# A gated MLP on TensorE: the turned hidden rows exchanged between partition quadrants directly, without DRAM

## The chip, the cores and the metric

One core of one Trainium2 chip. The program runs alone on it. The metric is the time of one execution on the device, in microseconds. Three executions of the kernel before took 663.47, 663.62 and 664.98 us (median 663.62).

## The reference

Input x has 32 samples of 128 rows and 512 columns, float32. Two layers follow, each added onto its input:

```python
out = einsum('btc,oc->bto', x, W_base) + b_base
h = einsum('btc,erc->bter', x, As)
x = x + out + 2.0 * einsum('bter,eor,be->bto', h, Bs, cond)      # layer 0, 8 x 16 low-rank columns
expert = argmax(cond, axis=-1)                                   # one of 8 experts per sample
up = einsum('bsd,bhd->bsh', x, W_up[expert]) + b_up[expert]      # 512 -> 1024
gate = einsum('bsd,bhd->bsh', x, W_gate[expert]) + b_gate[expert]
hidden = silu(up) * gate
x = x + einsum('bsh,bdh->bsd', hidden, W_down[expert]) + b_down[expert]   # 1024 -> 512
```

## The kernel before, in words

**Layer 0** runs over eight groups of four samples. **Layer 1** runs over the 32 samples in an order sorted by expert, which VectorE has made, so that an expert's weights are loaded once for a run of samples. The change and what follows concern layer 1.

Every product is made of three: each operand is split into a high half (ScalarE copies it to float32r) and a low half (VectorE subtracts), and TensorE multiplies high by high, low by high and high by low (`product`, L1001 to L1005). All matmuls are 128 x 128 on 512 columns.

A step of layer 1 for sample s is, on TensorE (`step`, L1100): four quarters of the up and gate products of sample s (48 matmuls), then the down product of sample s - 2 (24 matmuls). Around it:

- ScalarE (L602): `hidden_high` of sample s - 2 (L537, copies hid_t to hid_hi), `finish` of s - 3 (L564, result out of PSUM), new weights' high halves where the expert changes, silu of both halves, the biases seeded into PSUM (L525), x1's high half.
- VectorE (L942): `seed_down` (L855, residual row plus bias into PSUM), `hidden_low` (L882, hid_t less hid_hi to hid_lo), new weights' low halves, and for both halves of the hidden row `gated` (L865, gate times silu) and `turn_hidden` (L874).
- GpSimd's queue loads the next expert's weights, 12 chunks of 512 KB, each as soon as the buffer it goes into is converted, and the biases. A change of expert is thus a burst of some 6 MB.
- SyncE's queue (L327) issues all other transfers, in the written order.

**The turned rows.** The down product needs the hidden values with the hidden index on the partitions. `turn_hidden` transposes within blocks of 32 x 32, so what it writes to hid_turned (two buffers, for even and odd samples) is right inside a block of 32 partitions (a quadrant), and the blocks themselves still have to change places: block j of quadrant i belongs into quadrant j, place i. Before the change this is done through DRAM: `store_turned_hidden` (L300) writes the 512 KB of hid_turned to hid_dram, and in the next step `load_hidden` (L305) reads it back into hid_t in four transfers of 128 KB, one per quadrant of the destination, each in pieces of 1 KB. hid_t is a single buffer: the load of sample s - 1 waits until hidden_low of sample s - 2 has read it (`hid_lo_ready`).

The order on SyncE's queue in a step s: store the output of s - 3; load hid_t of s - 1; load x1 of s + 2; load resid (the residual rows) of s - 1, once seed_down of s - 2 is done; store hid_turned of s. The last sample's rows go half by half through another DRAM buffer (`store_tail_half`, `load_tail_half`, L314 to L325).

Of the kernel before, what the change touches and what calls it, by code (L numbers as in the profile page):

```python
# [18 lines left out]
F32 = mybir.dt.float32  # L19
# [7 lines left out]
P = 128  # L27
# [43 lines left out]
def program(nc, x_t, cond_row, cond_t, l0_w, l0_b, l1_w, l1_b, out):  # L71
    assert ER == P and S == P and G == 8 and CHUNKS == 12
    x1_dram = nc.dram_tensor("x1_scratch", (B, P, KD * S), F32, kind="Internal").ap()
    hid_dram = nc.dram_tensor("hid_scratch", (2, P, H), F32, kind="Internal").ap()
    tail_dram = nc.dram_tensor("tail_scratch", (2, P, N), F32, kind="Internal").ap()
    nat_dram = nc.dram_tensor("nat_scratch", (B, NQ, QUAD, NQ, P), F32, kind="Internal").ap()

    with ExitStack() as ctx:
# [112 lines left out]
        q_seeded, silu_ready, h_ready = sem("q_seeded"), sem("silu_ready"), sem("h_ready")  # L191
        hid_turn_done, hid_loaded = sem("hid_turn_done"), sem("hid_loaded")
        hid_stored = [sem(f"hid_stored{n}") for n in range(2)]
        tail_stored = [sem(f"tail_stored{n}") for n in range(2)]
# [39 lines left out]
        def _(sp):  # L234
# [64 lines left out]

            def store_turned_hidden(s, n):  # L300

                sp.wait_ge(hid_turn_done, s * 2 + 2)
                sp.dma_start(hid_dram[n], hid_turned[n][:, :]).then_inc(hid_stored[n], 16)

            def load_hidden(s, n, into, used):  # L305

                if used:
                    sp.wait_ge(hid_lo_ready, s)
                sp.wait_ge(hid_stored[n], (s - n) * 8 + 16)
                quads = hid_dram[n].rearrange("(i b) (j m) -> j b i m", i=NQ, j=NQ)  # L310
                for j in range(NQ):
                    sp.dma_start(into[j * QUAD:(j + 1) * QUAD, :].rearrange("b (i m) -> b i m", i=NQ), quads[j]).then_inc(hid_loaded, 16)

# [12 lines left out]

            def step(s, n, start=None, ahead_ends=False, last=False):  # L327
                if start is None or start >= 3:
                    store(s - 3, 1 - n)
                if start != 0:  # L330
                    load_hidden(s - 1, 1 - n, hid_t, start != 1)
                if not ahead_ends and start != 0:

                    sp.wait_ge(x1_lo_ready, s + 1)
                    load_x1(s + 2, n)
                if start is None or start > 1:

                    sp.wait_ge(d_seeded, s - 1)
                    load_resid(s - 1)
                if not last:  # L340
                    store_turned_hidden(s, n)
                if start == 0:
                    sp.wait_ge(nat_stored, 16 * NQ * G)
                    load_resid(0)
# [14 lines left out]
            step(B - 2, 0, ahead_ends=True)  # L359
            step(B - 1, 1, ahead_ends=True, last=True)  # L360
            store_tail_half(0)
# [84 lines left out]
        def _(act):  # L446
# [90 lines left out]
            def hidden_high(s):  # L537

                act.wait_ge(hid_loaded, s * 16 * NQ + 16 * NQ)
                act.wait_ge(down_used, s * DN)  # L540
                nc.scalar.activation(hid_hi[:, :].rearrange("p (k i a) -> p i k a", k=KH, i=NQ),  # L541
                                     hid_t[:, :].rearrange("p (i k a) -> p i k a", k=KH, i=NQ), ACT.Copy).then_inc(hid_hi_ready, 1)

            def tail_hidden_high():

                act.wait_ge(hid_loaded, (B - 2) * 16 * NQ + 16 * NQ)
                act.wait_ge(early_ready, B * EARLY)
# [123 lines left out]
        def _(dve):  # L671
# [202 lines left out]
            def turn_hidden(s, n, half, first=False):  # L874

                dve.wait_ge(h_ready, s * 2 + (half + 1))
                if half == 0 and not first:
                    dve.wait_ge(hid_stored[n], (s - n) * 8)
                nc.vector.transpose(hid_turned[n][:, :].rearrange("p (j k a) -> p k j a", j=NQ, k=KH)[:, half * KD:(half + 1) * KD],
# [274 lines left out]
```

## Time and profile before

| | |
|---|---|
| median of 3 runs | 663.62 us |
| the profiled execution's own time | 664.43 us |
| its span | 662.8 us |
| PE busy | 657.7 us, 99% of the span |
| DVE, ACT, POOL busy | 366.4, 299.9, 54.0 us |
| mean granted TensorE clock | 0.999 of full |
| DMA: hid_scratch stores | 31 of 512 KB |
| DMA: hid_scratch loads | 124 of 128 KB, median 3.1 us to landing |

The profile is of one execution. Times in it are us from the span's start. Engines are PE (TensorE), PEld (its weight loads), DVE (VectorE), ACT (ScalarE), POOL (GpSimd); SP is SyncE, and a q behind a name is the engine's sequencer, which issues transfers. q0 is the DMA queue of transfers that POOL issues, q1 that of SP. Matmuls overlap: each row of PE shows 0.39 us, and they start 0.227 us apart.

### The profile page before, as it was taken

Reading aid. Unit: us, or ns where it says so; the run is one execution under the profiler, and the core shown is the slowest. Engines: PE = TensorE matmul, PEld = TensorE weight load, DVE = VectorE, ACT = ScalarE, POOL = GpSimd, SP = SyncE. Lnnn points to the kernel's source line nnn. Section 1 sums busy time; section 2 is a strip of 40 time slices with the busy share of each in tenths; the row PEclk is TensorE's granted clock in tenths of the full one; section 3 lists DMA queues with packets and bytes.
Section 4 is the critical chain, followed back from the end, with each engine's and each line's share of the span. In section 5 each row is a group of like instructions: output and inputs, shape, how many; then the busy total and the mean of one; then the engine's idle time right before and its main releaser. Section 6 shows DMA issues by size and latency. Waiting matters only on the chain.

```text
span 662.8 us, 11233 instructions
## 1 busy us (share of the span) xinstructions
PE 657.7 (99%) x2888; PEld 541.8 (82%) x2888; DVE 366.4 (55%) x507; ACT 299.9 (45%) x436; POOL 54.0 (8%) x109
## 2 busy tenths in 40 slices
PE   9999999999999999999999999999999999999998
PEld 6888888888888888888888888888888887888886
DVE  4878887652357264736334736334748494635634
ACT  5232323322456364636335635335556574536533
POOL 0000000003002100300000300000313030100000
PEclk9999999999999999999999999999999999999999
DMA  8587988748977865886335885336889899743342
GB/s 285 136 250 242 319 263 256 215 129 272 314 238 260 296 190 174 263 280 186 111 111 178 291 271 162 111 111 204 286 269 378 277 356 321 247 163 117 104 120 87
DMA packets 80195, 146.49 MB, mean 221 GB/s; under 512 B 7217, under 2 KB 45362, under 8 KB 78258
## 3 DMA queue, kind: packets, MB, share of 16 engines
q1 hardware_dynamic: 60816, 82.73, 39.6%
q0 software_dynamic: 13888, 54.53, 24.4%
q10 hardware_dynamic: 5474, 9.06, 4.0%
q14 instruction: 14, 0.11, 0.1%
q8 instruction: 3, 0.05, 0.0%
HBM read 104.35 MB, written 41.94 MB: 221 GB/s over the span
## 4 chain that ended last, share of the span: by engine, by line
PE 99%; ACT 0%; POOL 0%; issue 0%; POOLq 0%
PE bank L1003 33%; PE bank L1004 33%; PE bank L1005 33%; PE bank L1059 1%; ACT row L568 0%; POOL warm L379 0%; PE bank L1023 0%; PE bank L1019 0%; PE bank L1021 0%; POOL one L378 0%; POOLq L1148 0%
## 5 line engine op out<-in xcount | busy, mean ns | idle before, releaser
L525 ACT ACTIVATE bank<-bias 128x512 f32 (+1 forms) x128 | 76.6, 600 | 98.8 <-DVE hidden L872 74.6
L1004 PE MATMUL bank<-w_lo,x_split_even 128*128 128x512 f32 x256 | 99.6, 389 | 0.0
L1003 PE MATMUL bank<-w_hi,x_split_even 128*128 128x512 f32 x256 | 99.6, 389 | 0.0
L1005 PE MATMUL bank<-w_hi,x_split_even 128*128 128x512 f32 x256 | 99.6, 389 | 0.0
L1003 PE MATMUL bank<-w_hi,x_split_odd 128*128 128x512 f32 x256 | 99.6, 389 | 0.0
L1004 PE MATMUL bank<-w_lo,x_split_odd 128*128 128x512 f32 x256 | 99.6, 389 | 0.0
L1005 PE MATMUL bank<-w_hi,x_split_odd 128*128 128x512 f32 x256 | 99.6, 389 | 0.0
L1003 PE MATMUL bank<-w_hi,hid_split 128*128 128x512 f32 x240 | 93.5, 389 | 0.2 <-DVE hid_split L886 0.2
L1004 PE MATMUL bank<-w_lo,hid_split 128*128 128x512 f32 x240 | 93.4, 389 | 0.0
L1005 PE MATMUL bank<-w_hi,hid_split 128*128 128x512 f32 x240 | 93.4, 389 | 0.0
L541 ACT ACTIVATE hid_split<-late 128x1024 fp32r<-128x1024 f32 x30 | 31.8, 1062 | 132.1 <-PE bank L1005 73.7
L872 DVE TENSOR_TENSOR hidden<-bank,early 128x512 f32<-128x512 f32 x64 | 44.0, 688 | 78.0 <-PE bank L1005 78.0
L860 DVE TENSOR_TENSOR bank<-row,bias 128x512 f32<-128x512 f32 x32 | 22.4, 699 | 100.3 <-DMA row<-nat_scratch 60.1
L776 DVE TENSOR_TENSOR w_lo<-raw,w_hi 128x1024 fp32r<-128x1024 f32 x54 | 63.2, 1210 | 17.8 <-ACT w_hi L580 17.3
L1003 PE MATMUL bank<-x_hi,l_hi 128*128 128x512 f32 x159 | 62.0, 390 | 0.0
L1004 PE MATMUL bank<-x_lo,l_hi 128*128 128x512 f32 x159 | 61.9, 389 | 0.0
L1005 PE MATMUL bank<-x_hi,l_lo 128*128 128x512 f32 x159 | 61.9, 389 | 0.0
L886 DVE TENSOR_TENSOR hid_split<-late,hid_split 128x1024 fp32r<-128x1024 f32 x30 | 36.6, 1222 | 36.5 <-ACT hid_split L541 36.4
L1003 PEld LDWEIGHTS bank<-w_hi,x_split_even 128*128 128x128 f32 x256 | 48.0, 188 | 10.0
L1004 PEld LDWEIGHTS bank<-w_lo,x_split_odd 128*128 128x128 f32 x256 | 48.0, 188 | 10.0
L1003 PEld LDWEIGHTS bank<-w_hi,x_split_odd 128*128 128x128 f32 x256 | 48.0, 188 | 10.0
L1004 PEld LDWEIGHTS bank<-w_lo,x_split_even 128*128 128x128 f32 x256 | 48.0, 188 | 10.0
(118 smaller groups left out, 881.1 us busy)
## 6 DMA issues: line engine op xcount, KB each, us to landing
raw<-l_w POOLq DMA_DIRECT2D x42, 512.0 KB, 5.5
raw_late<-l_w POOLq DMA_DIRECT2D x42, 512.0 KB, 9.1
late<-hid_scratch SPq DMA_DIRECT2D x124, 128.0 KB, 3.1
nat_scratch<-turned SPq DMA_DIRECT2D x32, 256.0 KB, 4.8
bias<-l_b POOLq DMA_DIRECT2D x8, 1024.0 KB, 7.1
hid_scratch<-late SPq DMA_DIRECT2D x16, 512.0 KB, 4.0
row<-nat_scratch SPq DMA_DIRECT2D x32, 256.0 KB, 3.1
out<-row SPq DMA_DIRECT2D x32, 256.0 KB, 2.1
```

Source lines behind the costliest of these rows:

```text
L525: nc.scalar.activation(q_ps[q][:, :], bias[:, bass.ds((run % 2) * BIAS + q * N, N)], ACT.Copy).then_inc(q_seeded, 1)
L541: nc.scalar.activation(hid_hi[:, :].rearrange("p (k i a) -> p i k a", k=KH, i=NQ), hid_t[:, :].rearrange("p (i k a) -> p i k a", k=KH, i=N ...
L776: return nc.vector.tensor_tensor(lo, whole, hi.bitcast(F32), ALU.subtract)
L860: nc.vector.tensor_tensor(d_ps[n][:, :].rearrange("t (k i a) -> t k i a", k=KD, i=NQ), resid[:, :].rearrange("t (i k a) -> t k i a", k=KD, ...
L872: nc.vector.tensor_tensor(hidden[:, :], q_ps[2 * half + 1][:, :], act_up[:, :], ALU.mult).then_inc(h_ready, 1)
L886: nc.vector.tensor_tensor(hid_lo[:, :].rearrange(by_quad, k=KH, i=NQ), hid_t[:, :].rearrange("p (i k a) -> p i k a", k=KH, i=NQ), hid_hi[: ...
L1003: nc.tensor.matmul(dst, still_hi, moving_hi, start=first and not onto, stop=False, skip_group_check=onto)
L1004: nc.tensor.matmul(dst, still_hi, moving_lo, start=False, stop=False, skip_group_check=onto)
L1005: return nc.tensor.matmul(dst, still_lo, moving_hi, start=False, stop=last, skip_group_check=onto)
L1059: nc.tensor.matmul(bank[5 + n % 3][:, :], warm[:, 0:P], warm[:, :], start=True, stop=True)
```

## The change

hid_dram, `store_turned_hidden` and `load_hidden` go. `exchange` stands at load_hidden's place in SyncE's order and moves each of the 16 blocks of 32 partitions x 1 KB from hid_turned straight to its place in hid_t. One semaphore, hid_moved, counts them: 16 transfers of 16 are 256 for each sample. Its waits: hidden_low of the sample before has read hid_t, and both halves are turned. ScalarE's `hidden_high` and VectorE's `turn_hidden` wait for hid_moved in place of hid_loaded and hid_stored. The last sample keeps its way through DRAM.

```diff
@@ -71,7 +71,6 @@
 def program(nc, x_t, cond_row, cond_t, l0_w, l0_b, l1_w, l1_b, out):
     assert ER == P and S == P and G == 8 and CHUNKS == 12
     x1_dram = nc.dram_tensor("x1_scratch", (B, P, KD * S), F32, kind="Internal").ap()
-    hid_dram = nc.dram_tensor("hid_scratch", (2, P, H), F32, kind="Internal").ap()
     tail_dram = nc.dram_tensor("tail_scratch", (2, P, N), F32, kind="Internal").ap()
     nat_dram = nc.dram_tensor("nat_scratch", (B, NQ, QUAD, NQ, P), F32, kind="Internal").ap()
 
@@ -189,8 +188,7 @@
         x1_loaded = [sem(f"x1_loaded{n}") for n in range(2)]
         x1_hi_ready, x1_lo_ready = sem("x1_hi_ready"), sem("x1_lo_ready")
         q_seeded, silu_ready, h_ready = sem("q_seeded"), sem("silu_ready"), sem("h_ready")
-        hid_turn_done, hid_loaded = sem("hid_turn_done"), sem("hid_loaded")
-        hid_stored = [sem(f"hid_stored{n}") for n in range(2)]
+        hid_turn_done, hid_moved = sem("hid_turn_done"), sem("hid_moved")
         tail_stored = [sem(f"tail_stored{n}") for n in range(2)]
         tail_loaded = [sem(f"tail_loaded{n}") for n in range(2)]
         hid_hi_ready, hid_lo_ready = sem("hid_hi_ready"), sem("hid_lo_ready")
@@ -297,19 +295,15 @@
                 sp.wait_ge(result_ready, s + 1)
                 sp.dma_start(out[bass.ds(sample, 1)].rearrange("a t d -> t (a d)"), result[n][:, :]).then_inc(stored[n], 16)
 
-            def store_turned_hidden(s, n):
-
-                sp.wait_ge(hid_turn_done, s * 2 + 2)
-                sp.dma_start(hid_dram[n], hid_turned[n][:, :]).then_inc(hid_stored[n], 16)
-
-            def load_hidden(s, n, into, used):
+            def exchange(s, n, used):
 
                 if used:
                     sp.wait_ge(hid_lo_ready, s)
-                sp.wait_ge(hid_stored[n], (s - n) * 8 + 16)
-                quads = hid_dram[n].rearrange("(i b) (j m) -> j b i m", i=NQ, j=NQ)
-                for j in range(NQ):
-                    sp.dma_start(into[j * QUAD:(j + 1) * QUAD, :].rearrange("b (i m) -> b i m", i=NQ), quads[j]).then_inc(hid_loaded, 16)
+                sp.wait_ge(hid_turn_done, s * 2 + 2)
+                for i in range(NQ):
+                    for j in range(NQ):
+                        sp.dma_start(hid_t[j * QUAD:(j + 1) * QUAD, i * QUAD * KH:(i + 1) * QUAD * KH],
+                                     hid_turned[n][i * QUAD:(i + 1) * QUAD, j * QUAD * KH:(j + 1) * QUAD * KH]).then_inc(hid_moved, 16)
 
             def store_tail_half(half):
 
@@ -324,11 +318,11 @@
                 for j in range(NQ):
                     sp.dma_start(last_hid_t[half][j * QUAD:(j + 1) * QUAD, :].rearrange("b (i m) -> b i m", i=NQ), quads[j]).then_inc(tail_loaded[half], 16)
 
-            def step(s, n, start=None, ahead_ends=False, last=False):
+            def step(s, n, start=None, ahead_ends=False):
                 if start is None or start >= 3:
                     store(s - 3, 1 - n)
                 if start != 0:
-                    load_hidden(s - 1, 1 - n, hid_t, start != 1)
+                    exchange(s - 1, 1 - n, start != 1)
                 if not ahead_ends and start != 0:
 
                     sp.wait_ge(x1_lo_ready, s + 1)
@@ -337,8 +331,6 @@
 
                     sp.wait_ge(d_seeded, s - 1)
                     load_resid(s - 1)
-                if not last:
-                    store_turned_hidden(s, n)
                 if start == 0:
                     sp.wait_ge(nat_stored, 16 * NQ * G)
                     load_resid(0)
@@ -357,7 +349,7 @@
                 step(i * 2, 0)
                 step(i * 2 + 1, 1)
             step(B - 2, 0, ahead_ends=True)
-            step(B - 1, 1, ahead_ends=True, last=True)
+            step(B - 1, 1, ahead_ends=True)
             store_tail_half(0)
             sp.wait_ge(x1_lo_ready, B)
             load_tail_half(0)
@@ -536,14 +528,14 @@
 
             def hidden_high(s):
 
-                act.wait_ge(hid_loaded, s * 16 * NQ + 16 * NQ)
+                act.wait_ge(hid_moved, s * 16 * NQ * NQ + 16 * NQ * NQ)
                 act.wait_ge(down_used, s * DN)
                 nc.scalar.activation(hid_hi[:, :].rearrange("p (k i a) -> p i k a", k=KH, i=NQ),
                                      hid_t[:, :].rearrange("p (i k a) -> p i k a", k=KH, i=NQ), ACT.Copy).then_inc(hid_hi_ready, 1)
 
             def tail_hidden_high():
 
-                act.wait_ge(hid_loaded, (B - 2) * 16 * NQ + 16 * NQ)
+                act.wait_ge(hid_moved, (B - 1) * 16 * NQ * NQ)
                 act.wait_ge(early_ready, B * EARLY)
                 nc.scalar.activation(tail_hi[0][:, :].rearrange("p (k i a) -> p i k a", k=KH, i=NQ),
                                      hid_t[:, :].rearrange("p (i k a) -> p i k a", k=KH, i=NQ), ACT.Copy).then_inc(hid_hi_ready, 1)
@@ -875,7 +867,7 @@
 
                 dve.wait_ge(h_ready, s * 2 + (half + 1))
                 if half == 0 and not first:
-                    dve.wait_ge(hid_stored[n], (s - n) * 8)
+                    dve.wait_ge(hid_moved, (s - 1) * 16 * NQ * NQ)
                 nc.vector.transpose(hid_turned[n][:, :].rearrange("p (j k a) -> p k j a", j=NQ, k=KH)[:, half * KD:(half + 1) * KD],
                                     hidden[:, :].rearrange("p (k j b) -> p k j b", k=KD, j=NQ)).then_inc(hid_turn_done, 1)
 
```

## Rows read from the trace of the kernel before

**Rows 1.** The page: TensorE's busy time and granted clock in 40 slices.
```profile
PE 657.7 (99%) x2888; PEld 541.8 (82%) x2888; DVE 366.4 (55%) x507; ACT 299.9 (45%) x436; POOL 54.0 (8%) x109
PEclk9999999999999999999999999999999999999999
```
**Rows 2.** PE's own waits: waiting line, releaser, us in total, times, longest.
```profile
PE bank L1003 <- DVE hid_split L886: 0.2, 1, 0.2
```
**Rows 3.** Timeline of SP's queue, a quiet step: start, us, line, what, count.
```profile
323.98 1.76 SPq L312 DMA_DIRECT2D late<-hid_scratch  x4
...
327.84 0.36 SPq L291 DMA_DIRECT2D row<-nat_scratch  x1
```
**Rows 4.** Lines L312 and L262: one issue, ns min/median/max; L312's landings.
```profile
L312 SPq DMA_DIRECT2D late<-hid_scratch x124: 318/432/1165, 154.2 to 635.9; - x124
...
DMA to landing us min/median/max: 2.5/3.1/11.5
...
L262 SPq DMA_DIRECT2D nat_scratch<-turned x32: 347/970/2071, 26.7 to 147.3; - x32
```
**Rows 5.** Timeline of ACT: hidden_high in a quiet step, [idle before <-releaser].
```profile
305.21 1.06 ACT L541 ACTIVATE hid_split<-late 128x1024 fp32r<-128x1024 f32 x1 [3.87 <-PE bank L1005]
```
**Rows 6.** DMA queues from 548 to 553 us: packets, MB, share of 16 engines.
```profile
q0 software_dynamic: 363, 1.33, 81.1%
q1 hardware_dynamic: 366, 0.34, 22.2%
```
**Rows 7.** Timelines around the first down product: SP, ACT, DVE, PE.
```profile
154.15 1.81 SPq L312 DMA_DIRECT2D late<-hid_scratch  x4
...
166.02 1.06 ACT L541 ACTIVATE hid_split<-late 128x1024 fp32r<-128x1024 f32 x1 [6.26 <-DMA late<-hid_scratch]
...
167.11 1.23 DVE L886 TENSOR_TENSOR hid_split<-late,hid_split 128x1024 fp32r<-128x1024 f32 x1 [5.88 <-ACT hid_split L541]
...
169.02 0.39 PE L1003 MATMUL bank<-w_hi,hid_split 128*128 128x512 f32 x1
```
**Rows 8.** DMA queues from 546.5 to 561 us.
```profile
q0 software_dynamic: 928, 3.34, 65.7%
q1 hardware_dynamic: 1108, 1.79, 34.4%
```
**Rows 9.** Timelines from 528 to 562 us, three bursts close together: PE, ACT, DVE, SP.
```profile
528.05 0.39 PE L1003 MATMUL bank<-w_hi,hid_split 128*128 128x512 f32 x1
...
533.69 1.06 ACT L541 ACTIVATE hid_split<-late 128x1024 fp32r<-128x1024 f32 x1 [0.39 <-PE bank L1005]
...
541.88 4.62 DVE L776 TENSOR_TENSOR w_lo<-raw_late,w_hi 128x1024 fp32r<-128x1024 f32 x4
...
542.28 1.74 SPq L312 DMA_DIRECT2D late<-hid_scratch  x4
...
544.38 0.39 PE L1003 MATMUL bank<-w_hi,hid_split 128*128 128x512 f32 x1
...
546.04 0.36 SPq L291 DMA_DIRECT2D row<-nat_scratch  x1
...
559.01 0.70 DVE L860 TENSOR_TENSOR bank<-row,bias 128x512 f32<-128x512 f32 x1 [8.24 <-DMA row<-nat_scratch]
...
561.09 0.49 PE L1003 MATMUL bank<-w_hi,hid_split 128*128 128x512 f32 x1 [0.23 <-DVE hid_split L886]
```
**Rows 10.** Timelines of the tail: SP, DVE, PE.
```profile
634.54 1.77 SPq L312 DMA_DIRECT2D late<-hid_scratch  x4
...
637.06 0.36 SPq L291 DMA_DIRECT2D row<-nat_scratch  x1
...
645.23 0.70 DVE L860 TENSOR_TENSOR bank<-row,bias 128x512 f32<-128x512 f32 x1 [0.78 <-issue]
...
646.97 4.62 DVE L776 TENSOR_TENSOR w_lo<-raw_late,w_hi 128x1024 fp32r<-128x1024 f32 x4
...
648.34 0.47 PE L1003 MATMUL bank<-w_hi,hid_tail 128*128 128x512 f32 x1
```

## The prediction

> **What bounds the kernel now.** I read the page first, then PE's own waits, then SP's timeline of a quiet step, then the three places where the turned rows come late. TensorE is busy 99% of the span at the upper of its two clock levels, 2.4 GHz (granted clock in tenths 9 or more) [rows 1], and the one wait of its matmuls inside the loops is 0.2 us [rows 2]. A matmul starts every 0.227 us and a step has 72, so a step is 16.3 us (the down products of two successive samples start at 528.05 and 544.38 [rows 9]). 2888 matmuls at 0.227 us are about 655 us of the 662.8. What is left is the first 5 us, the last output and a few tenths. So the kernel can hardly become faster by this change. It can become slower wherever a hidden half reaches hid_hi and hid_lo later than PE starts its down product.
>
> The sum is made against the profiled execution: span 662.8, its own time 664.43, so 1.6 us lie around the span. The median of the runs shown is 663.62, 0.8 below it, and I subtract that at the end. From no change, 0.3% (2.0 us) is about what a measurement of this kernel can tell.
>
> **What is removed.** The 512 KB store per sample (one issue of SP, 128 packets of 4 KB), its landing, and SP's wait for it. In a quiet step all of that is hidden: SP issues the four loads at 323.98, when hidden_low frees hid_t, long after the store has landed. Gain there: 0. In a weight burst the store's packets take DMA time. Below I count that: 0.5 MB at the roughly 400 GB/s of a saturated stretch, about 1.3 us.
>
> **What is added.** Sixteen transfers of 32 KB in place of four of 128 KB, at the same place in SP's order. The four take 1.76 us [rows 3], 0.32 for the first and 0.48 for each further one. No transfer of 32 KB is in the trace. Bounds for one issue: 0.32 (the shortest of L312) and 0.97 (the median of L262, four 256 KB stores in 512-byte pieces) [rows 4]. I take 0.48, because L312 is the nearest row (32 partitions, 1 KB pieces, back to back): 0.32 + 15 x 0.48 = 7.5 us. That is 5.8 us more than before. The loads of x1 and of resid are queued behind these issues on SP and go out 5.8 us later too. The new wait of DVE ahead of turning (hid_moved of two samples earlier) costs nothing: hidden_low of that sample stands ahead of it on DVE and already needed the same data. The new wait for hid_turn_done on SP is over at that point, since the rows were turned in the step before.
>
> **Quiet steps: 0.** Exchange from 323.98 to 331.5, landing 3.1 us after the last issue [rows 4], so 334.6. The next hidden_high starts at 305.21 plus two steps, 337.9 [rows 5]: 3.3 us of cover, and hid_lo has 8 us more before the down product. Resid goes from 327.84 to 333.6, lands at 336.7 and is wanted by seed_down ahead of hidden_low, at 339. x1 is wanted later still. If the cover were gone, the chain hidden_low, exchange, hidden_high, hidden_low would set the step (second rival).
>
> **First down product (about 169 us): +0.7.** The loads are issued at 154.15, hidden_high starts on their landing at 166.02, hidden_low ends at 168.34, and PE starts at 169.02 [rows 7]: 0.7 us of slack, and the first weight burst fills the DMA queues. In such a stretch both queues get equally many packets, 363 and 366 [rows 6], whatever their size. Five us, 16 engines: each queue gets 4.6 packets per us and engine. The loads are 32 data packets and 4 semaphore packets per engine, 36/4.6 = 7.8 us, as seen. The exchange is 32 and 16. If a semaphore packet takes a turn like a data packet, 12 turns more, each behind a 4 KB packet of the other queue (about 0.16 us): +2.0 us at the landing, +1.4 at PE. If it takes none: 0, as the last issue (161.4) plus the 4 us from issue to first service comes out at the same 166. Nothing in the trace separates the two; I take the middle.
>
> The Trainium skill (DMA: Bandwidth & Descriptors, Queues, rings and completion order) says that an engine alternates between queue rows packet by packet, where a packet may hold 9 to 17 descriptors. The trace agrees with the alternation, piece by piece. Were a weight chunk's eight pieces one packet (an estimate by that page: 8 x 0.16 = 1.3 us a turn), sixteen small packets would need some 20 us, and PE would wait up to 10 us at each of seven bursts; the equal counts of rows 6 speak against that.
>
> **Late bursts (500 to 561 us): -0.1.** Here PE already waits: hidden_low of the last of three bursts is late because seed_down ahead of it waits for resid (issued 546.04, used 559.01), and PE starts at 561.09 [rows 9], 0.4 us behind the cadence of the step before (544.38 and 16.3). From 546.5, when the loads' first packets are served, to 561 the DMA engines are full (65.7% and 34.4% [rows 8]). After the change that work of 14.5 us is shorter by the shares of two stores, the one issued ahead (533) and the one inside (551), 1.3 us each, and the 0.25 MB of the output store (0.7 us) stand behind resid: 546.5 + 14.5 - 2.6 - 0.7 = 557.7. So resid lands near 558, seed_down is 1 us earlier than 559.01, and PE's 0.4 us go. What is late next is the exchange itself (48 turns, 9.3 us, 556), still in time. One step earlier the exchange is issued at about 525 to 532.5 and its last pieces meet the burst whose first load POOL issues at 530.5. hidden_high, now at 533.69, may move to 535.5; DVE's conversion of the down weights, 541.88, moves with it, and its first chunk (1.2 us) ends at 544.9 instead of 543.1 against a down product due at 544.38. Ends 0 and +0.6, I take +0.3. Together -0.1. The single bursts have 2 to 3 us between hidden_low and PE (one has hidden_low's end at 296.6 against 299.6) and lose at most 2 of it.
>
> **Tail: +0.5.** The exchange of sample 30 starts at 634.54 and ends at 642.1. Resid follows 0.75 us behind, as now [rows 10]: issued at 642.85, landing 2.7 to 3.1 us later, 645.6 to 645.9. seed_down now starts at 645.23, and behind it on DVE are hid_tail and the first weight conversion (646.97, 1.2 us), on which PE starts at 648.34, already a tenth late. So 0.4 to 0.7 us arrive at PE in full; with the short issue of 0.32, none. The last sample's second half moves 3.4 us, to about 654.7, and is wanted at about 656.9: hidden.
>
> **Sum:** 0 + 0.7 - 0.1 + 0.5 = +1.1. Span 663.9, its time 665.5, median 664.7.
>
> **Rivals.**
> 1. *Turns of the small transfers decide (slower).* Every semaphore packet costs a turn, and pieces between quadrants are served no faster than from DRAM. Place: down product at 169 us, then 544 and the tail. Price +1.4, +0.6 with the 0.4 at 561 kept, +0.7: +2.7, so 666.3. It decides from 0.7 us of later landing of the first exchange; above 2.0 in sum it is slower. For: equal packet counts [rows 6], slack of only 0.7 [rows 7]. Against: the removed store frees 1.3 us.
> 2. *SP's issue becomes the bound (much slower).* The recurrence per step is 16c + 3.1 + 1.06 + 1.23 + 0.3. It passes 16.3 from c = 0.66 us. With c = 0.97 a step would be 21.2, 29 steps, +140 us: about 805. For: L262's 0.97. Against: L262 writes 512 pieces per issue, L312 128, this one 32.
> 3. *All hidden (same).* Short issues, no turn for semaphores: only the 0.4 us of 561 is left to gain, 663.2 to 663.6. Against: the tail's chain.
> 4. *Faster by over 0.3%.* Would need 2.0 us out of PE's order, where 0.4 us are idle.
>
> The Trainium skill (DMA: Bandwidth & Descriptors, Rules for kernel authors) speaks against this change: small transfers are to be joined, and under 64 KB one pays mostly overhead; its fit is 2.0 us and the bytes at 436 GB/s for each. Paid one after another that would be about 33 us an exchange and the second rival's kind of end. Rows 3 and 4 show four issues in 1.76 us that all land after 3.1 in the median, so the fixed part overlaps, and my sum does not pay it sixteen times.
>
> **Chances.** Forecast 0.37, all hidden 0.25, first rival 0.30, second (with milder forms between c = 0.66 and 0.97) 0.06, faster 0.02. Within 0.3%: 0.62. Slower: 0.36. Faster: 0.02. Range 663.0 to 669.0: down to all hidden, up past the first rival with its terms at their ends; the second is left out.
>
> **What would show it.** SP: sixteen issues in about 7.5 us (c about 0.48). ACT: hidden_high near 167 instead of 166, PE's first hid_split matmul near 169.7 instead of 169.02. PE at 561 without its wait, seed_down there near 558. PE at 648.34 moved by half a us against its own order. PE's waits in the loops together under 2 us. Wrong if PE waits in quiet steps (issue or landing mis-sized), if the first exchange lands before 166, or if the waits at 169, 544 and 648 sum to over 2 us.

## The result, and the profile after

The changed kernel takes **751.12 us** (median of 4 runs, 750.06 to 754.0) against 663.63 beside it: ratio 1.132 (95% interval 1.130 to 1.134). The prediction, 664.7 in 663.0 to 669.0, is 86 us too low, and the time lies far outside its range. The profiled execution has a span of 749.6 (its own time 751.22), 86.8 more than before.

The page of the changed kernel, busy time, granted clock in tenths by 40 slices, and the chain that ended last (it answers to [rows 1]; L305 is the exchange, L995 to L997 are the matmuls that were L1003 to L1005):

```profile
span 749.6 us, 11561 instructions
...
PE 680.7 (91%) x2888; PEld 552.8 (74%) x2888; DVE 362.3 (48%) x507; ACT 297.1 (40%) x436; POOL 54.0 (7%) x109
...
PEclk9999999998998999899999899999898989999988
...
SPq L305 39%; DMA row<-nat_scratch 9%; PE bank L995 7%; PE bank L996 7%; PE bank L997 7%; DVE hid_split L878 5%; DMA late<-late_odd 4%; SPq L228 3%; DMA late<-late 1%; SPq L285 1%; DVE w_lo L768 1%; ACT w_hi L572 1%; PE bank L1051 0%; DVEq L917 0%; DVE bank L852 0%
```

The first entry of the chain is the diagnosis: not PE but SP's queue, on one line, L305, which issues the transfers. PE's own waits (releaser, us in total, times, longest) answer to [rows 2], where there was one of 0.2 us:

```profile
PE bank L995 <- DVE w_lo L768: 53.1, 12, 11.1
PE bank L995 <- DVE hid_split L878: 6.9, 3, 5.2
PE bank L995 <- DVE x_split_even L768: 4.0, 5, 0.9
```

They sum to 64.0 us. PE's busy time rose by 23.0 (657.7 to 680.7) with the same 2888 matmuls, mostly since after a long wait they run at the lower clock level for a while (below). 64.0 + 23.0 is the 87 us of the span. Most of the waiting, 52 us, stands in eight places: the first down product (5.2 us of wait), the switches to new weights at about 223, 299, 409, 519, 559 and 600 us (5 to 8 us each), and the tail (11.2). A seventh switch, at 694 us, is the last one and has no loads of further weights behind it: it costs 2.4 us. In quiet steps PE waits about 1 us now and then.

**A quiet step.** SP's timeline (start, us, line, what, count), and ACT's and DVE's with the idle time before and its releaser. They answer to [rows 3]; ACT's line, between them, to [rows 5]:

```profile
343.47 10.03 SPq L305 DMA_DIRECT2D late<-late  x16
354.34 0.34 SPq L285 DMA_DIRECT2D early<-x_scratch  x1
355.50 0.33 SPq L289 DMA_DIRECT2D row<-nat_scratch  x1
...
360.65 10.05 SPq L305 DMA_DIRECT2D late<-late_odd  x16
```
```profile
354.84 1.06 ACT L533 ACTIVATE hid_split<-late 128x1024 fp32r<-128x1024 f32 x1 [2.50 <-DMA late<-late]
```
```profile
358.71 0.70 DVE L852 TENSOR_TENSOR bank<-row,bias 128x512 f32<-128x512 f32 x1 [6.44 <-DMA row<-nat_scratch]
359.32 1.22 DVE L878 TENSOR_TENSOR hid_split<-late,hid_split 128x1024 fp32r<-128x1024 f32 x1
```

Sixteen issues take 10.03 us, not 7.5. From them a ring closes: issues 10.03, then 0.84 to the load of x1, 1.16 to that of resid, 3.21 until seed_down (L852) has its row, 0.61 to hidden_low (L878), which takes 1.22 and frees hid_t, 0.11 to the next exchange. That is 17.18 us from exchange to exchange, and PE's step is 16.3. The exchange itself has landed by 354.84, when hidden_high starts, 3.9 us before seed_down has its row: what is late is resid, which stands behind sixteen issues on SP's queue.

**A switch to new weights.** ACT, DVE and PE in the first one behind the start; the exchange of that step was issued from 208.79 to 218.83:

```profile
223.59 1.06 ACT L533 ACTIVATE hid_split<-late 128x1024 fp32r<-128x1024 f32 x1 [8.97 <-DMA late<-late_odd]
...
225.03 1.05 ACT L572 ACTIVATE w_hi<-raw 128x1024 fp32r<-128x1024 f32 x1
...
226.10 1.23 DVE L768 TENSOR_TENSOR w_lo<-raw,w_hi 128x1024 fp32r<-128x1024 f32 x1 [8.40 <-ACT w_hi L572]
...
227.39 0.80 PE L995 MATMUL bank<-w_hi,x_split_odd 128*128 128x512 f32 x1 [5.16 <-DVE w_lo L768]
```

ACT runs in order. hidden_high (L533) waits 9 us for the exchange, and the high halves of the new weights (L572) stand behind it, though their data are there (no weight load is issued between 159 and 211 us, and those from 211 on are for the next expert). DVE's w_lo waits for them, and PE for w_lo, on the up product of the next sample: a product that has nothing to do with the turned rows.

**The first down product** (SP, ACT, PE; it answers to [rows 7]) and the DMA queues from 168 to 171 us (packets, MB, share; as [rows 6]):

```profile
153.70 11.07 SPq L305 DMA_DIRECT2D late<-late  x16
...
171.64 1.06 ACT L533 ACTIVATE hid_split<-late 128x1024 fp32r<-128x1024 f32 x1 [12.05 <-DMA late<-late]
...
174.20 0.79 PE L995 MATMUL bank<-w_hi,hid_split 128*128 128x512 f32 x1 [5.20 <-DVE hid_split L878]
```
```profile
q0 software_dynamic: 227, 0.84, 78.0%
q1 hardware_dynamic: 229, 0.24, 25.1%
```

The landing moved from 166.0 to 171.6 us, by 5.6, and PE waits 5.2.

**The clock after such a wait.** Stretches of PE (window, length, busy time and matmuls of PE, PEld, DVE, ACT, POOL, granted clock, DMA share, GB/s):

```profile
175.20:180.20 5.00, 5.00 (x13) 3.91 (x12) 2.10 (x4) 1.80 (x4) 0.00 (x0) 0.50 0.20 51
190.00:200.00 10.00, 10.00 (x46) 8.29 (x45) 4.50 (x6) 2.32 (x4) 0.53 (x1) 1.00 0.39 110
```

After the wait of 5.2 us the granted clock is 0.50, the 1.2 GHz level: 13 matmuls in 5 us, where the second stretch has 46 in 10. They start every 0.427 us instead of 0.227, so thirteen cost 13 x 0.200 = 2.6 us on top of the wait. Behind the eight long waits 6 to 14 matmuls start so slowly. By their starts in PE's timeline that is 1.3 to 2.9 us at each place and 18 of the 23 us by which PE's busy time grew.

**The tail** (SP, DVE, PE; it answers to [rows 10]):

```profile
715.98 10.28 SPq L305 DMA_DIRECT2D late<-late  x16
727.06 0.34 SPq L289 DMA_DIRECT2D row<-nat_scratch  x1
...
730.63 0.70 DVE L852 TENSOR_TENSOR bank<-row,bias 128x512 f32<-128x512 f32 x1 [11.76 <-DMA row<-nat_scratch]
...
733.74 0.76 PE L995 MATMUL bank<-w_hi,hid_tail 128*128 128x512 f32 x1 [11.15 <-DVE w_lo L768]
```

### The profile page after: what moved, and what is told of

Read it like the earlier page. It is cut to its first block, busy times and chain, and to the rows that moved or that the text cites. A ratio compares the mean times of both kernels' runs of the same rounds, so it can differ in the third digit from the quotient of the medians.

```text
span 749.6 us, 11561 instructions
## 1 busy us (share of the span) xinstructions
PE 680.7 (91%) x2888; PEld 552.8 (74%) x2888; DVE 362.3 (48%) x507; ACT 297.1 (40%) x436; POOL 54.0 (7%) x109
## 4 chain that ended last, share of the span: by engine, by line
SPq 43%; PE 22%; DMA 15%; issue 9%; DVE 7%; DVEq 2%; ACT 1%; ACTq 1%; POOL 0%; POOLq 0%
SPq L305 39%; DMA row<-nat_scratch 9%; PE bank L995 7%; PE bank L996 7%; PE bank L997 7%; DVE hid_split L878 5%; DMA late<-late_odd 4%; SPq L228 3%; DMA late<-late 1%; SPq L285 1%; DVE w_lo L768 1%; ACT w_hi L572 1%; PE bank L1051 0%; DVEq L917 0%; DVE bank L852 0%
## 5 line engine op out<-in xcount | busy, mean ns | idle before, releaser
L995 PE MATMUL bank<-w_hi,x_split_odd 128*128 128x512 f32 x256 | 106.1, 414 | 35.8 <-DVE w_lo L768 35.8
L852 DVE TENSOR_TENSOR bank<-row,bias 128x512 f32<-128x512 f32 x32 | 22.4, 699 | 237.4 <-DMA row<-nat_scratch 236.6
L533 ACT ACTIVATE hid_split<-late 128x1024 fp32r<-128x1024 f32 x30 | 31.8, 1060 | 224.7 <-DMA late<-late_odd 124.5
L995 PE MATMUL bank<-w_hi,x_split_even 128*128 128x512 f32 x256 | 100.3, 392 | 6.4 <-DVE x_split_even L768 4.0
L995 PE MATMUL bank<-w_hi,hid_split 128*128 128x512 f32 x240 | 95.7, 399 | 10.6 <-DVE hid_split L878 6.9
L996 PE MATMUL bank<-w_lo,x_split_odd 128*128 128x512 f32 x256 | 104.7, 409 | 0.0
L997 PE MATMUL bank<-w_hi,x_split_odd 128*128 128x512 f32 x256 | 104.2, 407 | 0.0
L997 PE MATMUL bank<-w_hi,x_split_even 128*128 128x512 f32 x256 | 99.6, 389 | 0.0
L997 PE MATMUL bank<-w_hi,hid_split 128*128 128x512 f32 x240 | 94.4, 393 | 0.0
L995 PEld LDWEIGHTS bank<-w_hi,x_split_odd 128*128 128x128 f32 x256 | 51.4, 201 | 49.3 <-DVE w_lo L768 38.4
L995 PEld LDWEIGHTS bank<-w_hi,hid_split 128*128 128x128 f32 x240 | 45.7, 190 | 23.5 <-issue 8.8
L995 PEld LDWEIGHTS bank<-w_hi,x_split_even 128*128 128x128 f32 x256 | 48.0, 188 | 18.9 <-issue 6.1
L997 PE MATMUL bank<-x_hi,l_lo 128*128 128x512 f32 x159 | 61.9, 389 | 0.0
L995 PE MATMUL bank<-x_hi,l_hi 128*128 128x512 f32 x159 | 61.9, 389 | 0.0
L997 PEld LDWEIGHTS bank<-w_hi,x_split_odd 128*128 128x128 f32 x256 | 51.1, 200 | 11.3
L996 PEld LDWEIGHTS bank<-w_lo,x_split_odd 128*128 128x128 f32 x256 | 51.4, 201 | 10.9
L997 PEld LDWEIGHTS bank<-w_hi,x_split_even 128*128 128x128 f32 x256 | 48.1, 188 | 10.1
```

The costliest lines, as they stand in the source:

```text
L852: nc.vector.tensor_tensor(d_ps[n][:, :].rearrange("t (k i a) -> t k i a", k=KD, i=NQ), resid[:, :].rearrange("t (i k a) -> t k i a", k=KD, ...
L995: nc.tensor.matmul(dst, still_hi, moving_hi, start=first and not onto, stop=False, skip_group_check=onto)
L996: nc.tensor.matmul(dst, still_hi, moving_lo, start=False, stop=False, skip_group_check=onto)
L997: return nc.tensor.matmul(dst, still_lo, moving_hi, start=False, stop=last, skip_group_check=onto)
```

## Experiments

Three questions were open: what an issue costs and on what that depends; whether the ring through resid is the whole loss (theory 1) or the places where weights arrive cost by themselves (theory 2); and for the latter, whether it is the order of the work, with ACT's conversions behind the exchange (2a), or contention of the DMA engines (2b). What exactly a theory number stands for is said in each expectation. Kernels are changes of the one after unless "before" is said.

### The price of an issue

Groups of transfers are added behind the last work of the kernel before, each group back to back on SP and waited for:

```
+ every = [(i, j) for i in range(NQ) for j in range(NQ)]
+ group([(block(hid_t, j, i), block(hid_turned[0], i, j)) for i, j in every])   # across quadrants
+ group([(block(hid_t, i, j), block(hid_turned[0], i, j)) for i, j in every])   # within a quadrant
+ group([(hid_t[:, q * C:(q + 1) * C], hid_turned[0][:, q * C:(q + 1) * C]) for q in range(NQ)])
...                            # to DRAM, from DRAM, DRAM to DRAM, 256-byte pieces, 16 partitions
+ group(... for j in range(NQ)])                                                # four of 32 x 4 KB
```

> The kernel before, with nine groups of transfers issued back to back from SP after the last output is stored, each group waited for; the output is untouched. In order: sixteen blocks of 32 partitions x 1 KB between quadrants (the exchange), sixteen within their quadrant, four of 128 partitions x 1 KB SBUF to SBUF, sixteen 32 x 1 KB SBUF to DRAM, sixteen DRAM to SBUF, sixteen DRAM to DRAM, sixteen 32 x 256 B between quadrants, sixteen 16 x 1 KB between quadrants, four 32 x 4 KB between quadrants. Theory A (both ends in SBUF make the issue longer): groups 1, 2, 3, 7, 8, 9 take about 0.63 us per issue, groups 4 to 6 about 0.48 or less. Theory B (crossing quadrants does): group 2 falls to about 0.48, group 1 stays at 0.63. Theory C (the issue grows with pieces or bytes): 7 and 8 are shorter than 1, and 3 and 9 longer. Span about 663 plus some 60 us of probes.

Measured, SP's timeline, the groups in the order above:

```profile
662.71 10.17 SPq L384 DMA_DIRECT2D late<-late  x16
...
674.16 10.04 SPq L384 DMA_DIRECT2D late<-late  x16
...
685.53 2.47 SPq L384 DMA_DIRECT2D late<-late  x4
...
689.52 7.31 SPq L384 DMA_DIRECT2D probe_scratch<-late  x16
...
697.99 7.26 SPq L384 DMA_DIRECT2D late<-probe_scratch  x16
...
706.57 10.04 SPq L384 DMA_DIRECT2D probe_scratch<-probe_scratch  x16
...
718.15 10.04 SPq L384 DMA_DIRECT2D late<-late  x16
...
729.37 9.99 SPq L384 DMA_DIRECT2D late<-late  x16
...
740.58 2.42 SPq L384 DMA_DIRECT2D late<-late  x4
```

Back-to-back issues are 0.464 us apart where one side is DRAM and the other SBUF, and 0.633 us apart where both sides are the same kind of memory, DRAM to DRAM too. Where both sides are SBUF, quadrants, pieces, bytes and partitions don't matter in what was tried (16 to 128 pieces an issue): halved partitions, 256-byte pieces or 128 partitions give the same. Between SBUF and DRAM the probe has only this one shape, and the 0.464 is not the price of every such transfer: L262 of [rows 4] also goes from SBUF to DRAM, in 512 pieces an issue, and takes 0.97. On what that depends was not tested. The theory that SBUF to SBUF as such is dear was half right, since DRAM to DRAM, expected at 0.48 at most, costs the same 0.633; the two that made it hang on pieces or on the crossing fell. The forecast took its 0.48 from the nearest row in size, a load from DRAM; the property that counts was the kind of memory at both ends.

### Resid ahead of the exchange (theory 1)

```
                 if start != 0:
                     ...
+                if start is None or start > 1:
+                    sp.wait_ge(d_seeded, s - 1)
+                    load_resid(s - 1)
                     exchange(s - 1, 1 - n, start != 1)
```
(and the same three lines taken away behind the exchange)

> The changed kernel, with the load of the residual rows ahead of the sixteen transfers in SyncE's order instead of behind them. Theory 1 (the ring hidden_low, sixteen issues, x1 load, resid load, its landing 3.0, seed_down, hidden_low sets the step, 17.2 us): the ring is now 10.0 issue + 2 landing + 1.06 + 1.23 + 0.3 = 14.6 us, under 16.3, so quiet steps are back at PE's cadence; what is left is late exchanges in the seven bursts, at most 10 us in all: 664 to 675, ratio to before 1.00 to 1.02. Theory 2 (the small transfers are served too slowly in weight bursts, the order on SP does not matter): stays above 720. Theory 3 (sixteen issues alone overload SP's queue): stays above 720 too, and SP shows no idle time.

717.53 us, ratio 1.081 (1.079 to 1.084), below the 720 of the theories by which the order on SP does not matter, and far above theory 1. SP's timeline, then PE's waits:

```profile
332.52 10.03 SPq L305 DMA_DIRECT2D late<-late  x16
...
347.35 10.05 SPq L305 DMA_DIRECT2D late<-late_odd  x16
```
```profile
PE bank L995 <- DVE w_lo L768: 32.2, 7, 8.0
PE bank L995 <- DVE hid_split L878: 4.3, 1, 4.3
```

The ring came out as expected, 14.8 us where 14.6 was foretold and below PE's 16.3, and the time did not: 717 where 664 to 675 was expected. So the resid ring is a real part, 33.6 us of 87, and theory 1 as the whole story fell: waits for w_lo of up to 8 us stay where new weights arrive.

The same edit on the kernel before, as a possible gain:

> The kernel before with resid loaded ahead of the hidden rows. The prediction read that PE's one wait (0.4 us at 561) hangs on resid's landing: it should go, 0.0 to 0.5 us faster, too little to be told from no change by the medians; the trace tells.

664.61 us against 664.61, ratio 1.001 (0.9995 to 1.0026). PE's wait for hid_split of [rows 9] is gone, and another has come:

```profile
PE bank L1003 <- DVE x_split_even L776: 0.8, 1, 0.8
```

No difference, and no version found beats the kernel before.

### Fewer issues

The exchange leaves transfers out behind the first sample, here four of sixteen:

```
+LEFT_OUT = ((0, 0), (1, 1), (2, 2), (3, 3))
...
+                        if used and (i, j) in LEFT_OUT:
+                            continue
```

> The changed kernel with twelve of the sixteen transfers: the four blocks that stay in their quadrant are left out after the first sample, so part of the result is computed from old rows. The issues then take 12 x 0.63 = 7.6 us, what the prediction had for sixteen. Theory 1: ring 17.2 - 2.5 = 14.7 us, quiet steps at PE's cadence, bursts recovered from within a few steps: 664 to 675. If the prediction was wrong in more than the cost of an issue, it stays well above that, 690 or more. Theory 2 (service in bursts decides): 48 turns become 36, about a quarter of the loss goes: 725 to 735.

> As the kernel with twelve, but with fourteen transfers (two blocks left out after the first sample, so part of the result is computed from old rows). Theory 1: ring 17.2 - 1.27 = 15.9 us, just under PE's 16.3: quiet steps at PE's cadence, but only 0.4 us of slack per step against the bursts, so most of the bursts' part of the loss stays: 690 to 725. Theory 2: an eighth of the loss goes, 740.

Twelve: 683.31 us, 1.029 (1.026 to 1.032), between the 664 to 675 of theory 1 and the 690 or more that stood for a prediction wrong in more than the cost of an issue. Fourteen: 710.39, 1.069 (1.066 to 1.071), inside 690 to 725. PE's largest waits with twelve:

```profile
PE bank L999 <- DVE w_lo L772: 6.3, 5, 3.2
```

The time follows the count of issues (16, 14, 12: 751, 710, 683), steeply: two issues are 1.25 us of SP a step, times 29 steps 36 us, against 41 and 27. With twelve, SP is busy 7.5 us per exchange, just what was predicted for sixteen, and 19 us are still lost.

### The predicted issue time itself

The kernel before, its store kept, with its four loads cut into sixteen of 32 KB:

```
-    sp.dma_start(into[j * QUAD:(j + 1) * QUAD, :].rearrange(...), quads[j]).then_inc(hid_loaded, 16)
+    for i in range(NQ):
+        sp.dma_start(into[j * QUAD:(j + 1) * QUAD, i * QUAD * KH:(i + 1) * QUAD * KH], quads[j][:, i, :]).then_inc(hid_loaded, 16)
```

> The kernel before (through DRAM) with its four loads of 128 KB cut into sixteen of 32 KB. By the probe an issue between DRAM and SBUF takes 0.464 us, so sixteen take 7.3, the 7.5 that the prediction had for the exchange, and every other term of it can be read here with the issue as it was predicted. Theory 1 (only the cost of an issue was mis-sized): 664 to 667. Theory 2 (bursts were mis-sized too: the sixteen small transfers land far later than four in a burst, ScalarE waits for them in order ahead of new weights, PE waits for the weights and its clock falls): waits at the first down product (about 169 us), in the close bursts after 500 us and in the tail, 675 to 690, as with twelve transfers (683).

699.83 us, 1.053 (1.051 to 1.055). SP and ACT, then PE's waits:

```profile
328.09 7.27 SPq L313 DMA_DIRECT2D late<-hid_scratch  x16
...
154.53 8.42 SPq L313 DMA_DIRECT2D late<-hid_scratch  x16
...
171.79 1.06 ACT L542 ACTIVATE hid_split<-late 128x1024 fp32r<-128x1024 f32 x1 [11.95 <-DMA late<-hid_scratch]
```
```profile
PE bank L1004 <- DVE w_lo L777: 14.6, 5, 5.0
PE bank L1004 <- DVE hid_split L887: 5.8, 3, 5.1
```

This is the run that comes nearest to judging the prediction's other terms, since here its issue time holds: sixteen in 7.27 us. It still loses 35 us, outside both 664 to 667 (only the issue mis-sized) and 675 to 690, nearer the latter. It is no pure test of them, though: it keeps the 512 KB store whose removal the prediction counted as a gain in bursts. The run with twelve transfers has the same issue time, no store and fewer transfers, and its waits for w_lo sum to 6.3 us in place of 14.6; the two stand on either side of the kernel that was predicted. The first down product is as late as in the changed kernel (hidden_high at 171.79 against 171.64) with issues that end 1.8 us earlier. So the issue time alone does not set that place; turns in the full queues are what both kernels share there.

### Issues without the exchange's work

The kernel before, its four loads kept, and thirteen tiny DRAM-to-DRAM transfers of 512 bytes issued behind them:

```
+                for m in range(PAD):
+                    sp.dma_start(pad_dram[m], x_t[0][0:32, 4 * m:4 * m + 4]).then_inc(padded, 16)
```

> The kernel before (four loads through DRAM), with thirteen transfers of 512 B from DRAM to DRAM issued right behind the loads in every step. By the probe they take 0.633 us each to issue, so loads and padding take 10.1 us, as the exchange does, but the hidden rows themselves land early; only what stands behind on SyncE's queue (x1, resid) is late. If the ring through resid is what sets quiet steps: 17.2 us a step here too, and with bursts 690 to 710. If late hidden rows themselves are what matters in quiet steps: quiet steps of 16.3, 664 to 672.

761.59 us, 1.146 (1.144 to 1.148). SP in a quiet step:

```profile
351.71 1.74 SPq L315 DMA_DIRECT2D late<-hid_scratch  x4
353.57 8.12 SPq L319 DMA_DIRECT2D pad_scratch<-x_t  x13
...
363.72 0.36 SPq L294 DMA_DIRECT2D row<-nat_scratch  x1
...
368.69 1.75 SPq L315 DMA_DIRECT2D late<-hid_scratch  x4
```

The ring is as expected, 17.0 us (17.2 foretold), and the time is over the expected 690 to 710 by 50. The hidden rows land early here and it helps nothing: resid goes out behind the issues at 363.72, and seed_down waits 6.35 us for its row, to 366.74. The ring closes there, as in the changed kernel. So moving rows between quadrants is not what costs in quiet steps; the time of the issues ahead of resid is. Why this kernel is 10 us slower still than the changed one was not taken apart.

### Contention or ACT's order where weights arrive

ACT's order first (theory 2 in this expectation, 2a in the next two): resid ahead as above, and new weights' high halves for the up product ahead of hidden_high on ACT:

```
+                if start != 0:
+                    switch(word, s, mid=range(EARLY, UG))
                 ...                                   # hidden_high stands here
-                if start != 0:
-                    switch(word, s, mid=range(EARLY, UG), down=() if start is not None and start < 3 else range(UG, CHUNKS))
+                if start is None or start >= 3:
+                    switch(word, s, down=range(UG, CHUNKS))
```

> The changed kernel with resid ahead of the exchange (717) and, on ScalarE, the high halves of the new weights of chunks 5 to 7 ahead of hidden_high instead of behind it. Theory 2: PE's waits for w_lo (32.2 us in seven places with resid first alone) and the slow clock behind them go, the waits at the first down product and in the tail stay: 680 to 695. Rival (the weights are late because the burst's DMA is full, not because ScalarE waits for the exchange): 705 or more.

680.44 us, 1.025 (1.022 to 1.027), at the lower end of the expected 680 to 695; late weights by full DMA queues alone would have left 705 or more. PE's waits:

```profile
PE bank L997 <- DVE hid_split L880: 4.3, 1, 4.3
PE bank L997 <- DVE w_lo L770: 4.0, 2, 2.6
```

37.1 us from one change of order, against the kernel with resid ahead: its waits for w_lo went from 32.2 us in seven places, three of them over 6 us at switches, to 4.0 in two, and with them most of the time at the lower clock level. ACT's order without resid ahead was not run.

Then contention (2b), with later bursts that load an eighth of the bytes and leave the rest of the later experts' weights out:

```
-                            load_chunk(expert, c)
+                            load_chunk(expert, c, P)      # 128 of 1024 columns
```

> The changed kernel with the weights of every change of expert but the first loaded in part (128 of 1024 columns of each chunk), so the later bursts move an eighth of the bytes, and results of later experts are wrong; the first burst has 2 MB more. Theory 2a (the ring of issues and conversions sets the long steps, contention adds little): the six later waits for w_lo stay within a few us of 6 each, 720 to 745. Theory 2b (contention of the transfers makes them): they go, 690 to 705, the quiet ring of 17.2 us a step left.

> Both: resid ahead of the exchange, and thin bursts but for the first (results of later experts are wrong). Theory 2a: about 700 to 710, as resid first alone less a little. Theory 2b: 675 to 685, what is left being the first down product, its slow clock and the tail.

With the change alone 734.32 us, 1.105 (1.103 to 1.107), inside the 720 to 745 of 2a; with resid ahead too 686.75, 1.033 (1.031 to 1.035), just above 2b's 675 to 685. The largest of PE's waits of the first:

```profile
PE bank L999 <- DVE w_lo L772: 36.0, 13, 9.6
```

Thin bursts give back 17 us with resid behind, where PE's waits at the six switches shrink to 2 to 4 us each, and 31 with resid ahead. One run speaks for 2a and the other for 2b, so they are not rivals: the wait at a switch is a chain of two links, an exchange that lands late (which the weight packets make later) and weights that wait behind it on ACT. With resid ahead, breaking either link (37 us by ACT's order, 31 by thin bursts) removes most of what is left, so the gains can't be added; with the ring still in place thin bursts alone leave 36 us of waits for w_lo.

### The two ends through DRAM again

The kernel with both orders changed, with the rows of the first sample and of sample 30 stored and loaded in four as before:

```
+                if start == 1:
+                    load_hidden(0, 1)
+                elif ends:
+                    load_hidden(B - 2, 2)
+                elif start != 0:
+                    exchange(s - 1, 1 - n, True)
```

> The exchange with resid ahead of it and ScalarE's new weights ahead of hidden_high (680), and the rows of the first sample and of sample 30 through DRAM with four loads again. The waits at the first down product (4.4 us and the slow clock behind it) and in the tail (2.7 and slow clock) should go; left are the close bursts between 525 and 562: 667 to 672.

673.63 us, 1.014 (1.013 to 1.016), just above the expected 667 to 672:

```profile
PE bank L1019 <- DVE hid_split L902: 1.9, 2, 1.0
PE bank L1019 <- DVE w_lo L792: 1.8, 1, 1.8
```

The ladder from the changed kernel down: 751.1; resid ahead 717.5 (-33.6); weights ahead of hidden_high on ACT 680.4 (-37.1); both ends through DRAM 673.6 (-6.8). The last 9 us (664.61 beside it) were not taken apart: PE's waits of at least a microsecond there, with a stretch at the lower clock level behind one of them, are seen, but no run removes them.

## Why the prediction was wrong, point by point

**Sound:** what bounds the kernel before (PE at 99%, so hardly anything to win), the list of what is issued behind the sixteen, and where trouble would stand: 169 us, the bursts, the tail. The store's removal gained nothing that can be seen.

1. **Price of an issue.** The step "I take 0.48, because L312 is the nearest row": 0.633 measured, 10.0 us in place of 7.5. Its bounds (0.32 to 0.97) held it, and the value was taken by size and not by what lies at both ends; the sample of [rows 4] has no transfer with both ends in one kind of memory.
2. **The ring of the second rival.** It was closed through the landing of the exchange and hidden_high, 16c + 5.7, with its threshold at 0.66, just above 0.633: by that formula the changed kernel is safe at 15.8 us. The ring that decides goes through resid, two issues further down the same queue: 17.18 - 10.03 = 7.15, so 16c + 7.15, with its threshold at 0.57. The prediction had computed resid's landing (336.7 against 339) for one step, from a state in which nothing was late yet, and had not asked whether the step then repeats. The rival was right in kind, an SP ring past 16.3 us, though not in the ring it drew; it had a chance of 0.06, and its range was left out.
3. **Quiet steps 0.** With c = 0.48 this would stand: 7.5 + 7.15 = 14.7 (14.8 measured with sixteen loads of 7.27 us). With 0.633 it is 17.2 against 16.3. The 28 steps from the exchange at 191.12 to that at 715.98 take 524.9 us, 68 above 28 x 16.3: 41 of these lie in the six steps with a dear switch (22 to 25 us each), 3 in the seventh, and 25 in the other 21, which take 17.5 us each in the mean. PE's waits outside the eight places and the seventh switch sum to 9 us only. For the rest of the 25 it still has cover; the ring uses that up, and PE pays at the next switch.
4. **Bursts -0.1, single ones "lose at most 2 us".** The largest miss. The step followed the exchange to hidden_high and on to the down product, and in one late burst to the down weights that ACT converts behind it (+0.3). It never asked for the up weights, which stand behind hidden_high too, and through them for the next up product: six waits of 5 to 8 us. The runs with about the predicted issue time show that the term was wrong by itself: waits for w_lo of 14.6 us with sixteen loads and the store, 6.3 with twelve transfers.
5. **First down product +0.7 (0 to +1.4).** 5.2 us and the clock. The question left open, whether a semaphore packet takes a turn, is answered: 227 packets of one queue against 229 of the other, with the small packets counted (83 of the 456 are under 512 bytes). The +2.0 of the first rival's working is still too small against +5.6 at the landing. From 158 to 163 us the exchange's queue served 256 packets against 445 of the other, where the kernel before has 347 and 343. That fits a queue which has not yet issued all it has to send and so loses turns; the landing is the same, though, with issues that end 1.8 us earlier (171.79; 285 packets against 396). And the exchange, still under way at 164, meets larger packets of the other queue, 7.0 KB in the mean from 163.7 to 165.7, where the last pieces of the kernel before, from 162 to 165, met packets of 3.6 KB. (The prediction's 4 us from issue to first service were long too: in the kernel before, the first piece is served at 157.04, 2.9 us behind the issue.) How the 5.6 us divide between turns, late issues and larger packets stays open.
6. **Tail +0.5.** 11.2 us. Resid was taken to follow "0.75 us behind" an exchange ended at 642.1. It still does (727.06 behind 726.26), but the sixteen issues take 10.28 us in place of the 7.5 of the sum, and they do not start until hidden_low has freed hid_t, which the ring had made late against PE; and seed_down is followed by the conversion for which PE waits. With both orders changed and the ends through DRAM no wait of PE inside the loops is over 1.8 us.
7. **A term that was missing.** Each wait of 5 us was priced at its own length, if at all. It costs 1.3 to 2.9 us more in matmuls at the 1.2 GHz level: 18 us behind the eight long waits, a fifth of the loss.

The Trainium skill (DMA: Bandwidth & Descriptors, Rules for kernel authors) advises joining small transfers, since under 64 KB one pays mostly overhead. The prediction set that aside because the landings overlap. They do (1.9 us in the median behind an issue), and the rule was right in its direction here through the part that does not overlap, 0.633 us of SP for each. The 2.0 us that the prediction took from it as a price for each are a fit for transfers that GpSimd issues; these are SP's. The Trainium skill (DMA: Bandwidth & Descriptors, Issuing engines are not separate DMA queues) holds the sequencer's time to begin a DMA to be usually small beside the DMA. Here it is not: each issue takes 0.633 us beside 1.9 us to its landing, and as only the landings overlap, sixteen take 10.0 us and the last lands 1.9 us after its own issue began.

## What to carry to other kernels

Price a queue's issues as engine time, by the kind of memory at both ends and by their number, and close every ring through what is queued *behind* them, not only through their own data; compare it with the step of the bounding engine. For each wait that a change makes longer, list what stands behind it in order on that engine and who waits for that: here other weights on ACT, worth 37 us by a change of order once resid was ahead. Where a kernel has one exposed wait of some 5 us, add the matmuls that then run at the lower clock level (here 1.5 to 2.9 us behind each wait of 5 to 8).

## What the runs showed of the hardware

- SP's issues: 0.464 us apart for 32 KB in 1 KB pieces from DRAM to SBUF or back; 0.633 where both ends are SBUF, the same for 8 KB and 128 KB, for 16, 32 and 128 partitions, within a quadrant and across, and 0.633 for 32 KB and 512 bytes where both are DRAM. In the whole changed kernel:

```profile
L305 SPq DMA_DIRECT2D late<-late x256: 507/591/1280, 153.7 to 725.8; - x128
...
DMA to landing us min/median/max: 1.8/1.9/7.4
```

- From SBUF to SBUF the data land 1.9 us after the issue in the median, against 3.1 for the loads from DRAM [rows 4]. That is the size and not the way: cut to the same 32 KB, the loads from DRAM land after 1.9 us too (1.5 to 9.2, the kernel with sixteen loads). So the exchange has no quicker landing, only no store ahead of it.
- Two full queues share the engines by packets, and small packets count (227 and 229, with 83 under 512 bytes among them, as [rows 6]).
- After a wait of 5.2 us TensorE's granted clock is 0.50 for about thirteen matmuls, then 1.00 again.
